# Expert stage of a transformer and Mamba kernel: blocks of 512 rows, both products made as columns

## Chip, core and metric

One NeuronCore of a Trainium2 chip. The metric is the device time of one execution in microseconds (us); of several executions the median counts. All data of the stage changed are fp32.

## What is computed

Two layers over x of shape [2, 2048, 256]: causal attention, a mixture of experts beside a dense "abel" path, a Mamba block and a ternary linear layer. The change touches the mixture of experts alone:

```python
xn = (x - mu) * jax.lax.rsqrt(var + EPS) * ln_g + ln_b          # 4096 rows of 256
logits = xn @ gate_w_moe + gate_b_moe                           # E = 8 experts
tw, ti = jax.lax.top_k(logits, 2)
tw = jax.nn.softmax(tw, axis=-1)
h = gelu(einsum('bsd,edf->besf', xn, w1) + b1)                  # 256 -> 1024
eo = einsum('besf,efd->besd', h, w2) + b2                       # 1024 -> 256
moe = einsum('besd,bse->bsd', eo, wdense)                       # wdense: tw at the two chosen experts
```

The kernel computes only the two chosen experts of each row, 8192 (row, expert) pairs.

## The kernel before

One program for the five engines, in five stages. At the end of a stage each engine drains and waits until all five have arrived (`stage_end`, line 458). Stage 1 projects q, k, v, the abel path and the gate. VectorE then counts the pairs of each expert (lines 1440 to 1467) and gives each pair a slot: each expert's slots begin at a multiple of P = 128. `eid` and `eidi` hold the expert of each of the NBLK = 72 blocks. Stage 2 is attention in 8 periods (groups of heads); in each period GpSimd also scatters 512 rows, twice each, into `expert_in` in DRAM (`scatter`), which SyncE (SP) has filled with zeros before (line 604). Stage 3 is the expert stage, stage 4 gathers each row's two results from `expert_out` and makes x1 and the ternary layer, stage 5 is the Mamba scan.

Stage 3, per block of 128 rows:
- SP loads the rows (`load_block`, L628) and stores the result (`store_block`, L632). The weights of all eight experts lie in SBUF: W1 (L609) is loaded early in stage 2, W2 (L618) half before stage 2's last period and half at the stage's start, b2b (L639) at the stage's start. `load_rows` is L567; the store of attention rows is L579.
- TensorE transposes the rows (`rows_in`, L1984). In `hidden` the columns xgT are the stationary operand and W1 of the block's expert (a value_load of `eidi` gives it) streams, 512 columns per product; a bias product with a row mask `pcur` in front adds b1 (GpSimd copies pcur, L821). `turn` (L2005) transposes hg eight times, and `down` multiplies the columns hT, stationary, with W2, 256 columns per product. All matmuls stand on the helper's line L1752. The order of a turn of the loop is hidden(j), rows_in(j+1), down(j-1), turn(j).
- ScalarE makes xgT with the norm's scale and bias (`columns`, L1103) and the gelu of 1024 columns (L1110).
- VectorE copies the turned columns to hT (`turned`, L1549) and makes the result rows with bias and their dot product with rwb (`result`, L1556 to L1559).

The block loops of all engines are hardware loops over pairs of blocks. The main code of TensorE's:

```python
with pe.Fori(0, NBLK // 2 - 1) as i:
    for par in (1, 0):
        j = i * 2 + (2 - par)
        hidden(j, par)
        rows_in(j + 1, 1 - par)
        down(j - 1, 1 - par)
        turn(j, par)
```

Of the kernel before, what the change touches and what calls it, by code (L numbers as in the profile page):

```python
# [40 lines left out]
HG = 4  # L41
# [18 lines left out]
TOPK = 2  # L60


NBLK = TOPK * NT + E
# [134 lines left out]
def build(nc, x, aw, ab, pw, pb, ln_g, ln_b, abel_w, abel_b, gate_w, gate_b, w1, b1, w2, b2, gens, gens_t,  # L198
          mix_w, mix_b, in_wt, conv_w, conv_b, xp_wt, dt_wt, dt_b, a_log, dd, out_wt, tern_wt, alpha, tern_b, out):
    with ExitStack() as ctx:  # L200
# [32 lines left out]
        xs_d = dram("expert_in", [NBLK * P, D])  # L233
        ys_d = dram("expert_out", [NBLK * P, YW])
# [33 lines left out]
        b3 = sb("b3", [P, DF // 2], BF16, at=m0)  # L268
        pickb = sb("pickb", [P, NBLK], BF16, at=m0)
        rid = sb("rid", [P, 4], I32, at=m0)  # L270
        pcur = sb("pcur", [P, 2], BF16, at=m0)
        rof = sb("rof", [P, 4], at=m0)
# [50 lines left out]
        W1 = sb("W1", [P, E, KD, DF], at=mw)  # L323
# [10 lines left out]
        sb("gap", [P, 56], at=m2)  # L334
# [5 lines left out]
        n3 = sb("n3", [HG * TPC, CPB, 3, P], BF16, at=m2)  # L340
        nr = sb("nr", [HG * TPC, P], at=m2)
        zero = sb("zero", [P, 1, D], at=m2)
        bt, br = Pt[:, 0, :], Pt[:, 1, :]
# [128 lines left out]
        def _(sp):  # L472
# [95 lines left out]

            def period(g, par, plan, base, more, stack):
                load_rows(g)  # L570
                if more:
                    sp.wait_ge(s_vg, g + 1)
                    load_v(g + 1)
                for r, u in enumerate(ring_of(plan)):
# [14 lines left out]
            sp.wait_ge(s_bz, 1)  # L589
            for j in range(2):  # L590
                for a in range(3):
                    sp.dma_start(bt[32 * j + E * a:32 * j + E * a + E, :], b1[:, j * CH:(j + 1) * CH]).then_inc(s_b, 16)

# [9 lines left out]
            for c in range(NBLK // 8):  # L603
                sp.dma_start(rows(xs_d)[:, c * 8:(c + 1) * 8, :], zero[:, :, :].broadcast_to([P, 8, D])).then_inc(s_zd, 16)
# [3 lines left out]
            for e in range(E):  # L608
                sp.dma_start(W1[:, e, :, :], w1[e, :, :].rearrange("(k p) f -> p k f", p=P)).then_inc(s_ew, 16)  # L609
# [6 lines left out]
            def load_w2(experts):  # L616
                for e in experts:
                    sp.dma_start(W2[:, e, :, :], w2[e, :, :].rearrange("(k p) f -> p k f", p=P)).then_inc(s_ew2, 16)  # L618

            sp.wait_ge(s_pv, (NG - 1) * STEPS + 2)  # L620
            load_w2(range(1, 5))
            period(NG - 1, 1, LAST_PLAN, NM + (NG - 1) * NR, False, False)
            sp.wait_ge(s_aod, 16 * (NG * CPB + 1))
# [3 lines left out]
            def load_block(i, par):  # L627
                sp.dma_start(xg[:, par, :], xs_d[ds(i * P, P), :]).then_inc(s_xg[par], 16)  # L628

            def store_block(i, par):  # L630
                sp.wait_ge(s_yb, i + 2)
                sp.dma_start(ys_d[ds(i * P, P), :], yb[:, par, :]).then_inc(s_ys[par], 16)  # L632

            sp.sem_inc(s_ys[0], 16)
            sp.sem_inc(s_ys[1], 16)
            load_block(0, 0)
            load_block(1, 1)
            load_w2((0, 5, 6, 7))
            sp.dma_start(b2b[:, :, :], b2.rearrange("(a e) n -> a e n", a=1).broadcast_to([P, E, D])).then_inc(s_b, 16)  # L639
            sp.wait_ge(s_tp, 1)  # L640
            load_block(2, 0)
            with sp.Fori(0, NBLK // 2 - 2) as i:
                for par in range(2):
                    sp.wait_ge(s_tp, i * 2 + (par + 2))
                    load_block(i * 2 + (par + 3), 1 - par)
                    store_block(i * 2 + par, par)
            sp.wait_ge(s_tp, NBLK - 2)
            load_block(NBLK - 1, 1)
            store_block(NBLK - 4, 0)
            store_block(NBLK - 3, 1)  # L650
            store_block(NBLK - 2, 0)
            store_block(NBLK - 1, 1)
            for par in range(2):
                sp.wait_ge(s_ys[par], 16 * (NBLK // 2 + 1))
# [56 lines left out]
        def _(pool):  # L711
# [84 lines left out]
            pool.wait_ge(s_zd, 16 * (NBLK // 8))  # L796
# [21 lines left out]
            def expert_rows(i, par):  # L818

                pool.wait_ge(s_hid, i + 1)  # L820
                pool.tensor_copy(pcur[0:64, par:par + 1], pickb[0:64, ds(i, 1)]).then_inc(s_pick, 1)  # L821

            with pool.Fori(0, NBLK // 2) as i:
                for par in range(2):
                    expert_rows(i * 2 + par, par)
# [126 lines left out]
        def _(act):  # L952
# [142 lines left out]
            act.sem_inc(s_xgT, 1)  # L1095
            act.sem_inc(s_gelu, 2)

            def columns(i, par):

                act.wait_ge(s_tp, i + 1)  # L1100
                act.wait_ge(s_hid, i + 1)
                for k in range(KD):
                    ins = act.activation(xgT[:, par, k, :], ps[:, 6, k * P:(k + 1) * P], ACT.Identity,  # L1103
                                         bias=lng[:, 1, k:k + 1], scale=lng[:, 0, k:k + 1])
                ins.then_inc(s_xgT, 1)

            def gelu(i, par):
                act.wait_ge(s_hid, i + 3)
                act.wait_ge(s_turn, i + 1)
                act.activation(hg[:, par, :], ps[:, 2 * par:2 * par + 2, :].rearrange("p a n -> p (a n)"), ACT.Gelu).then_inc(s_gelu, 1)  # L1110

            columns(0, 0)
            gelu(0, 0)
            columns(1, 1)
            with act.Fori(0, NBLK // 2 - 1) as i:
                for par in (1, 0):
                    j = i * 2 + (2 - par)
                    gelu(j, par)
                    columns(j + 1, 1 - par)
            gelu(NBLK - 1, 1)  # L1120
# [203 lines left out]
        def _(dve):  # L1324
# [121 lines left out]
            dv.link(dve.tensor_scalar(exi[:, 0, :], run[:, :, NT - 1], float(P - 1), None, ALU.add))  # L1446
            dv.link(dve.tensor_single_scalar(exi[:, 1, :], exi[:, 0, :], P.bit_length() - 1, ALU.logical_shift_right))
# [3 lines left out]
            dv.link(dve.tensor_scalar(ex[:, 3, :], ex[:, 2, :], float(P), None, ALU.mult))  # L1451
# [56 lines left out]
            def expert_biases():  # L1508

                h = slice(0, 64)  # L1510
                dve.wait_ge(s_b, 6 * 16)
                dve.wait_ge(s_bz, 2)
                dv.mark(dve.tensor_single_scalar(rid[:, 1:2], rid[:, 0:1], E - 1, ALU.bitwise_and))
                dv.link(dve.tensor_single_scalar(rid[:, 2:3], rid[:, 0:1], 31, ALU.bitwise_and))
                dv.mark(dve.tensor_copy(rof[:, 0:1], rid[:, 1:2]))
                dv.mark(dve.tensor_scalar(rof[:, 1:2], rid[:, 2:3], float(E), -1.0, ALU.is_ge, ALU.mult))
                dv.link(dve.tensor_scalar(rof[:, 2:3], rid[:, 2:3], float(2 * E), -1.0, ALU.is_ge, ALU.mult))
                dv.mark(dve.tensor_scalar(pickb[:, :], eid[:, :], rof[:, 0:1], None, ALU.is_equal))
                for a in (1, 2):
                    dv.link(dve.tensor_copy(b3[h, :], (bt, br)[a - 1][h, :]))  # L1520
                    dv.link(dve.scalar_tensor_tensor(out=br[h, :], in0=b3[h, :], scalar=rof[h, a:a + 1], in1=(bt, br)[a - 1][h, :],
# [771 lines left out]
```

## Time and profile before

| | |
|---|---|
| median of 3 runs | 3248.08 us (3248.04 to 3249.59) |
| the profiled execution | 3248.33 us, its span in the trace 3246.6 us |
| mean granted clock of TensorE | 0.931 of full speed |
| busy share of the span | TensorE 88%, VectorE 65%, ScalarE 44%, GpSimd 39% |
| the expert stage in the trace | from about 1383 to 2019.5 us |
| moved by DMA | 176.37 MB, mean 54 GB/s |

Times in the trace count from the start of the span. "PE" is TensorE's matmul stream, "PEld" its weight loads (they overlap PE), DVE is VectorE, ACT ScalarE, POOL GpSimd, SPq SyncE's sequencer with its DMA issues. Matmuls are pipelined: the duration of one is longer than the step from one to the next, so the steps are read from start times or from sums over many. "Idle before" names how long the engine idled and what ended it; "issue" is time in which it waited for nothing that the profile shows.

### The profile page before, as it was taken

The page shows a single profiled execution, that of the slowest core. Times are in us where ns is not written, and L with a number is a line of the kernel's source. Part 1 is how long each engine was busy: PE and PEld are TensorE (multiplying, and loading weights), DVE is VectorE, ACT ScalarE, POOL GpSimd, SP SyncE. Part 2 cuts the span into 40 slices and gives each one's busy share as a digit, 9 for nine tenths or more (in the row PEclk, how much of TensorE's full clock was granted, in tenths as well). Part 3 has the DMA queues.
Part 4 walks back from the last instruction along what each step waited for, and adds up shares of the span by engine and source line. Part 5 has one row for each costly group of instructions (what it writes and reads, how often), then busy time and mean ns, then how long its engine had stood idle before and what let it go on. Part 6 is the DMA issues. An engine that isn't in the chain of part 4 may idle for free.

```text
span 3246.6 us, 44876 instructions
## 1 busy us (share of the span) xinstructions
PE 2866.4 (88%) x14054; PEld 1312.8 (40%) x14055; DVE 2118.9 (65%) x2956; ACT 1441.0 (44%) x2500; POOL 1274.6 (39%) x1473
## 2 busy tenths in 40 slices
PE   6888888898888988889999998788899899999976
PEld 4555423233233232256666665663222232232222
DVE  7776576676666766022222222554999999999997
ACT  4521456565565655711212121425445545545442
POOL 3330122111221112200000001845888888898885
PEclk9999999898898988989999999888899899998988
DMA  6783404313132132031111112630000000000000
GB/s 208 205 158 117 131 16 69 50 27 58 30 59 47 27 48 69 25 92 29 32 31 31 31 31 57 221 122 7 1 14 20 1 20 20 1 20 13 1 13 20
DMA packets 175049, 176.37 MB, mean 54 GB/s; under 512 B 50666, under 2 KB 151533, under 8 KB 174765
## 3 DMA queue, kind: packets, MB, share of 16 engines
q1 hardware_dynamic: 168748, 157.52, 19.6%
q0 software_dynamic: 6144, 16.82, 1.6%
q8 instruction: 92, 1.51, 0.2%
q14 instruction: 65, 0.52, 0.1%
HBM read 100.46 MB, written 73.83 MB: 54 GB/s over the span
## 4 chain that ended last, share of the span: by engine, by line
PE 53%; DVE 17%; issue 9%; POOL 9%; ACT 4%; DMA 2%; another core or an unknown queue 1%; SPq 1%; POOLq 0%; DVEq 0%; ACTq 0%
PE ps L1752 50%; DVE hh L1718 6%; POOL Ch L934 5%; DVE mp L1479 5%; DVE ps L1705 2%; PE ps L2005 2%; DMA qk<-qk_parts 1%; ACT Pt L1084 1%; DVE tl L1695 1%; ACT dA L1264 1%; POOL dt L900 1%; POOL dtx L894 1%; PE ps L1953 1%; POOL dtx L903 1%
## 5 line engine op out<-in xcount | busy, mean ns | idle before, releaser
L1479 DVE TENSOR_REDUCE mp<-ps 128x1 f32<-128x1024 f32 (+7 forms) x768 | 669.3, 909 | 287.5 <-PE ps L1752 260.0
L1084 ACT ACTIVATE Pt<-ps 128x512 f32<-128x512 f32 (+3 forms) x1280 | 611.7, 539 | 386.5 <-PE ps L1752 356.0
L1752 PE MATMUL ps<-qk 99*128 99x512 bf16 (+7 forms) x2560 | 646.1, 364 | 114.1 <-DVE mp L1479 62.8
L934 POOL TENSOR_TENSOR Ch<-hh,Cb 128x1024 f32<-128x1024 f32 x256 | 603.3, 2359 | 40.9 <-DVE hh L1718 40.9
L792 POOL TENSOR_SCALAR_AFFINE_SELECT Pt<-Pt 128x128 f32<-128x128 f32 x512 | 146.5, 292 | 904.0 <-ACT Pt L1084 896.8
L1718 DVE TENSOR_TENSOR_SCAN hh<-dA,hst,ps 128x512 f32<-128x512 f32 x384 | 473.0, 1262 | 0.0
L1752 PEld LDWEIGHTS ps<-qk 99*128 99x128 bf16 (+1 forms) x2560 | 214.0, 100 | 582.0 <-DVE mp L1479 216.6
L1264 ACT ACTIVATE dA<-ps 128x1024 f32<-128x1024 f32 x256 | 261.6, 1022 | 356.4 <-PE ps L1752 356.0
L1752 PE MATMUL ps<-dtx,pick 32*128 32x512 f32 x1024 | 325.0, 685 | 74.3 <-DVE hh L1718 73.5
L1705 DVE TENSOR_TENSOR ps<-ps,Bb 128x512 f32<-128x512 f32 x512 | 325.6, 681 | 28.4 <-PE ps L1752 28.0
L1752 PE MATMUL ps<-dt,WA 32*128 32x512 f32 x1024 | 321.0, 705 | 15.6 <-ACT dA L1264 14.6
L1752 PE MATMUL ps<-Pt,vg 128*32 128x512 f32 (+3 forms) x2560 | 320.7, 575 | 1.8 <-POOL Pt L792 1.8
L1556 DVE TENSOR_TENSOR yb<-ps,b2b 128x256 f32<-128x256 f32 x72 | 30.6, 425 | 436.6 <-issue 424.7
L1110 ACT ACTIVATE hg<-ps 128x1024 f32<-128x1024 f32 x72 | 73.7, 1023 | 491.1 <-PE ps L1752 491.1
L1752 PE MATMUL ps<-W,xgT 128*128 x576 | 270.8, 614 | 0.0
L1752 PE MATMUL ps<-W,hT 128*128 x1152 | 262.3, 381 | 2.5 <-DVE hT L1549 2.5
L821 POOL COPY pcur<-pickb 64x1 bf16 x72 | 12.9, 179 | 594.1 <-PE ps L1752 588.4
L1752 PEld LDWEIGHTS ps<-W,hT 128*128 128x128 f32 x1152 | 214.5, 191 | 29.8 <-issue 3.2
L1752 PEld LDWEIGHTS ps<-dtx,pick 32*128 32x128 f32 x1024 | 90.6, 198 | 269.6 <-DVE hh L1718 201.1
L1752 PE MATMUL ps<-Ch,fold 128*32 128x512 f32 x1024 | 154.4, 679 | 5.4 <-DVE hh L1718 5.0
L1752 PEld LDWEIGHTS ps<-W,xgT 128*128 128x128 f32 x576 | 105.2, 193 | 122.7 <-issue 122.7
L1718 DVE TENSOR_TENSOR_SCAN hh<-dA,ps 128x512 f32<-128x512 f32 x128 | 149.9, 1203 | 0.7 <-ACT dA L1264 0.7
(306 smaller groups left out, 3526.0 us busy)
## 6 DMA issues: line engine op xcount, KB each, us to landing
qk<-qk_parts SPq DMA_DIRECT2D x192, 128.0 KB, 5.7
W<-in_L_ffn_w SPq DMA_DIRECT2D x16, 1024.0 KB, 10.8
qk_parts<-q SPq DMA_DIRECT2D x32, 384.0 KB, 3.0
expert_out<-yb SPq DMA_DIRECT2D x72, 128.5 KB, 2.5
expert_in<-zero SPq DMA_DIRECT2D x9, 1024.0 KB, 10.4
xg<-expert_in SPq DMA_DIRECT2D x72, 128.0 KB, 2.7
X<-in_L_attn_x SPq DMA_DIRECT2D x2, 2048.0 KB, 10.2
x_rows<-x2h SPq DMA_DIRECT2D x8, 512.0 KB, 5.9
```

Source lines behind the costliest of these rows:

```text
L792: pool.affine_select(out=t, in_=t, compare_op=ALU.is_ge, fill=0.0, base=0, pattern=[[1, P]], channel_multiplier=-1).then_inc(s_tri, 1)
L894: pool.tensor_tensor(p, p, t, ALU.mult).then_inc(s_poly, 1)
L900: pool.tensor_tensor(dt[:, par, d, :], dt[:, par, d, :], tl[:, d, :], ALU.add).then_inc(s_dt, 1)
L934: pool.tensor_tensor(Ch[:, k % 6, :, :], hh[:, k % HRING, :, :], Cb[:, par:par + 1, :].broadcast_to([P, 2, CH]), ALU.mult).then_inc(s_Ch, 1)
L1084: act.activation(Pt[:, n % PRING, q0:CH], ps[:, 4 + n % SRING, q0:CH], ACT.Exp, scale=SCALE).then_inc(s_exp, 1)
L1110: act.activation(hg[:, par, :], ps[:, 2 * par:2 * par + 2, :].rearrange("p a n -> p (a n)"), ACT.Gelu).then_inc(s_gelu, 1)
L1264: act.activation(dA[:, k % ARING, :, :], ps[:, 0:2, :], ACT.Exp).then_inc(s_dA, 1)
L1479: dve.tensor_reduce(mp[:, qc, h, t % TPC, k0 // 1024:k0 // 1024 + 1], slot[:, 0:n], AX.X, ALU.max).then_inc(s_free, 1)
L1705: dve.tensor_tensor(b, b, Bb[:, par, :], ALU.mult).then_inc(s_Bu, 1)
L1718: ins = dve.tensor_tensor_scan(hh[:, k % HRING, a, :], dA[:, k % ARING, a, :], ps[:, 2 + 2 * (k % 2) + a, :], start, ALU.mult, ALU.add)
L1752: return pe.matmul(o, lhsT, rhs, start=start, stop=stop, **kw)
L2005: last = pe.transpose(ps[:, 4 + f // 4, f % 4 * P:(f % 4 + 1) * P], hg[:, par, f * P:(f + 1) * P], idf[:, :])
```

## The change

Blocks are of CH = 512 rows, each expert's slots begin at a multiple of 512, and there are NBLK = (2 x 4096 + 8 x 511) // 512 = 23 of them. The host lays w1, w2, b1 and b2 of an expert side by side (a rearrangement only), and SP loads them for each block, 2.1 MB (4106 values for each of 128 partitions), into a ring of three. Both products have the weights as the stationary operand and the rows' columns streaming, 512 each: `hidden` makes 128 hidden features of 512 rows per two calls, ScalarE's gelu adds b1 as its bias and writes hT directly, `down` makes yT in two banks, VectorE adds b2, and `rows_out` transposes yT back to rows. The transposes of hg, the bias products, pcur, pickb, b3, expert_biases, W1, W2 and b2b are gone. The loops of stage 3 are unrolled. The zero fill is of 23 x 512 rows. The first two row blocks are loaded ahead of stage 2's last store, and SP waits for the attention rows' stores at the end of stage 3, not of stage 2. Some tiles move in SBUF.

```diff
-NBLK = TOPK * NT + E
+NBLK = (TOPK * T + E * (CH - 1)) // CH
+WRING = 3
+EW = KD * DF + KF * D + KF + KD
...
-        W1 = sb("W1", [P, E, KD, DF], at=mw)
+        we = sb("we", [P, WRING, EW], at=mw)
+        xg = sb("xg", [P, 2, TPC, D], at=mw)
...
+            def load_block(i, par):
+                sp.dma_start(xg[:, par, :, :], rows(xs_d)[:, i * TPC:(i + 1) * TPC, :]).then_inc(s_xg[par], 16)
...
+                    if not more and r == len(steps) - 1:
+                        sp.wait_ge(s_sent, NG + 1)
+                        load_block(0, 0)
+                        load_block(1, 1)
...
-            for c in range(NBLK // 8):
-                sp.dma_start(rows(xs_d)[:, c * 8:(c + 1) * 8, :], zero[:, :, :].broadcast_to([P, 8, D])).then_inc(s_zd, 16)
+            for c in range(NBLK):
+                sp.dma_start(rows(xs_d)[:, c * TPC:(c + 1) * TPC, :], zero[:, :, :].broadcast_to(BIG)).then_inc(s_zd, 16)
...
+            def load_experts(i):
+
+                e = sp.value_load(eidi[0:1, i:i + 1], min_val=0, max_val=E - 1)
+                sp.dma_start(we[:, i % WRING, :], experts[ds(e, 1), :, :].rearrange("a p n -> (a p) n")).then_inc(s_we[i % WRING], 16)
+
+            for i in range(WRING):
+                load_experts(i)
...
+            def store_block(i, par):
+                sp.wait_ge(s_yb, 2 * i + 2)
+                sp.dma_start(rows(ys_d)[:, i * TPC:(i + 1) * TPC, :], yb[:, par, :, :]).then_inc(s_ys[par], 16)
+
+            for i in range(NBLK):
+                if i + 2 < NBLK:
+                    sp.wait_ge(s_tp, 2 * i + 2)
+                    load_block(i + 2, i % 2)
+                if i and i + 2 < NBLK:
+                    sp.wait_ge(s_hT, 2 * i)
+                    load_experts(i + 2)
+                if i:
+                    store_block(i - 1, (i - 1) % 2)
...
+            def columns(i, k):
+
+                act.wait_ge(s_tp, 2 * i + k + 1)
+                act.activation(xgT[:, k, :], ps[:, 5 + k, :], ACT.Identity,
+                               bias=lng[:, 1, k:k + 1], scale=lng[:, 0, k:k + 1]).then_inc(s_xgT, 1)
+
+            def gelu(i, f):
+                act.wait_ge(s_hid, i * KF + f + 1)
+                act.activation(hT[:, f, :], ps[:, (i * KF + f) % 3, :], ACT.Gelu, bias=b1[:, i % WRING, f:f + 1]).then_inc(s_gelu, 1)
...
+            def biased_columns(i):
+
                 dve.wait_ge(s_dn, i + 1)
+                for k in range(KD):
+                    dve.tensor_scalar(yT[:, k, :], ps[:, 3 + k, :], b2[:, i % WRING, k:k + 1], None, ALU.add).then_inc(s_hT, 1)
+
+            def result(i, h):
+
+                par, own = i % 2, slice(2 * h, 2 * h + 2)
+                dve.wait_ge(s_turn, 2 * i + h + 1)
+                if i > 1:
+                    dve.wait_ge(s_ys[par], 16 * (i // 2))
+                dve.tensor_copy(yb[:, par, own, 0:D], ps[:, 7, :].rearrange("p (t n) -> p t n", n=D)).then_inc(s_yr, 1)
+                dve.wait_ge(s_yr, 2 * i + h + 1)
+                dv.link(dve.tensor_tensor(yp[:, :, :], yb[:, par, own, 0:D],
+                                          rwb[:, :].rearrange("p (a n) -> p a n", a=1).broadcast_to([P, 2, D]), ALU.mult))
+                dve.tensor_reduce(yb[:, par, own, D], yp[:, :, :], AX.X, ALU.add).then_inc(s_yb, 1)
...
+            def hidden(i, f):
+
+                n = i * KF + f
+                if f == 0:
+                    pe.wait_ge(s_we[i % WRING], i // WRING * 16 + 16)
+                    pe.wait_ge(s_xgT, 2 * i + 2)
+                if n > 2:
+                    pe.wait_ge(s_gelu, n - 2)
                 for k in range(KD):
+                    last = mm(ps[:, n % 3, :], w1[:, i % WRING, k, f * P:(f + 1) * P], xgT[:, k, :], k == 0, k == KD - 1)
+                last.then_inc(s_hid, 1)
+
+            def down(i, f):
+                if f == 0 and i:
+                    pe.wait_ge(s_hT, 2 * i)
+                pe.wait_ge(s_gelu, i * KF + f + 1)
+                for k in range(KD):
+                    last = mm(ps[:, 3 + k, :], w2[:, i % WRING, f, k * P:(k + 1) * P], hT[:, f, :], f == 0, f == KF - 1)
+                if f == KF - 1:
+                    last.then_inc(s_dn, 1)
+
+            def rows_out(i, h):
+
+                pe.wait_ge(s_hT, 2 * i + 2)
+                if 2 * i + h:
+                    pe.wait_ge(s_yr, 2 * i + h)
+                for t in range(2):
                     for k in range(KD):
+                        last = pe.transpose(ps[:, 7, t * D + k * P:t * D + (k + 1) * P],
+                                            yT[:, k, (2 * h + t) * P:(2 * h + t + 1) * P], idf[:, :])
+                last.then_inc(s_turn, 1)
+
+            for k in range(KD):
+                rows_in(0, k)
+            for i in range(NBLK):
                 for f in range(KF):
+                    hidden(i, f)
+                    if i and f in (3, 6):
+                        rows_out(i - 1, f // 6)
                 for f in range(KF):
+                    down(i, f)
+                    if i + 1 < NBLK and f in (1, 3):
+                        rows_in(i + 1, f // 3)
+            for h in range(2):
+                rows_out(NBLK - 1, h)
```

## Rows read from the trace of the kernel before

**Rows 1.** The page: span, and the chain that ended last, by engine.
```profile
span 3246.6 us, 44876 instructions
...
PE 53%; DVE 17%; issue 9%; POOL 9%; ACT 4%; DMA 2%; another core or an unknown queue 1%; SPq 1%; POOLq 0%; DVEq 0%; ACTq 0%
```

**Rows 2.** Groups, 1386 to 2016 us: names, count | busy us, mean ns | idle before.
```profile
L1752 PE MATMUL ps<-W,xgT 128*128 x576 | 270.8, 614 | 0.0
L1752 PE MATMUL ps<-W,hT 128*128 x1152 | 262.3, 381 | 2.5 <-DVE hT L1549 2.5
...
L2005 PE MATMUL ps<-idf,hg 128*128 128x128 f32 x576 | 74.7, 273 | 0.9 <-ACT hg L1110 0.9
```

**Rows 3.** Windows: stretch, us, busy by engine (instructions), TensorE's granted clock, DMA share, GB/s.
```profile
1390.00:1393.00 3.00, 3.00 (x5) 1.18 (x4) 0.00 (x0) 0.00 (x0) 0.00 (x0) 0.52 1.08 353
...
1401.13:1998.69 597.56, 597.53 (x2520) 398.57 (x2521) 166.97 (x277) 120.43 (x210) 12.37 (x69) 1.00 0.14 31
```

**Rows 4.** Timeline of TensorE, one period: start, duration, instructions merged.
```profile
1708.76 1.04 PE L2005 MATMUL ps<-idf,hg 128*128 128x128 f32 x8
...
1709.73 0.39 PE L1752 MATMUL ps<-b,pcur 24*128 24x512 bf16 x2
...
1710.05 3.70 PE L1752 MATMUL ps<-W,xgT 128*128 x8
...
1710.58 0.19 PEld L1752 LDWEIGHTS ps<-W,xgT 128*128 128x128 f32 x1 [0.24 <-issue]
...
1713.16 0.14 PEld L1984 LDWEIGHTS ps<-idf,xg 128*128 128x128 f32 x1 [0.24 <-issue]
...
1713.58 0.38 PE L1984 MATMUL ps<-idf,xg 128*128 128x128 f32 x2
...
1713.69 3.32 PEld L1752 LDWEIGHTS ps<-W,hT 128*128 128x128 f32 x16
1713.80 3.62 PE L1752 MATMUL ps<-W,hT 128*128 x16
...
1717.26 1.04 PE L2005 MATMUL ps<-idf,hg 128*128 128x128 f32 x8
```

**Rows 5.** Timeline, attention's end and the first block of the expert stage.
```profile
1381.31 0.42 DVE L1505 TENSOR_TENSOR ao<-ps,rec 128x256 f32<-128x256 f32 x1
1381.76 0.37 SPq L579 DMA_DIRECT2D attn_rows<-ao  x1
...
1386.72 0.66 PE L1984 MATMUL ps<-idf,xg 128*128 128x128 f32 x2 [5.81 <-DMA xg<-expert_in]
...
1388.81 5.71 PE L1752 MATMUL ps<-W,xgT 128*128 x8
```

**Rows 6.** Timeline, last block of the expert stage and the start of stage 4.
```profile
2009.56 5.40 PE L1752 MATMUL ps<-W,hT 128*128 x16 [2.52 <-DVE hT L1549]
...
2016.66 0.42 DVE L1559 TENSOR_REDUCE yb<-yp 128x1 f32<-128x256 f32 x1
2019.50 0.42 ACT L1126 ACTIVATE tq<-tw 128x256 f32<-128x256 f32 x1 [15.73 <-SPq L460]
```

**Rows 7.** Groups of one form, whole span: operations on 128 x 512 fp32 like the added ones.
```profile
L1007 ACT ACTIVATE qf<-ps,bqk 128x512 f32<-128x512 f32 x32 | 22.0, 687 | 66.8 <-DVE q L1398 35.5 <-PE ps L1752 31.3
...
L1390 DVE TENSOR_SCALAR x2c<-ps,lng 128x512 f32<-128x512 f32 x16 | 12.1, 801 | 6.6 <-PE ps L1849 6.6
...
L1528 DVE TENSOR_TENSOR gt<-rot,mixw 128x512 f32<-128x512 f32 x1 | 0.7, 693 | 16.0 <-ACT rot L1066 16.0
```

**Rows 8.** DMA issues: KB each, median us from issue to landing.
```profile
v_rows<-Vc SPq DMA_DIRECT2D x8, 512.0 KB, 3.0
...
x2g<-x_rows SPq DMA_DIRECT2D x8, 512.0 KB, 12.1
```

**Rows 9.** Waits, 190 to 1385 us: engine waiting <- releaser: us, times, longest.
```profile
PE ps L1752 <- DMA qk<-qk_parts: 22.5, 6, 4.0
```

**Rows 10.** Groups of one form, VectorE, 190 to 204 us: the table of experts.
```profile
L1464 DVE SCALAR_TENSOR_TENSOR eid<-blk,ex,eid 128x72 f32<-128x72 f32 x8 | 2.4, 294 | 0.3
```

More of the change, by code:

```diff
@@ L333, in build @@
         mn = sb("mn", [P, CPB, HG * TPC], at=m2)
-        sb("gap", [P, 56], at=m2)
+        n3 = sb("n3", [HG * TPC, CPB, 3, P], BF16, at=m2)
+        nr = sb("nr", [HG * TPC, P], at=m2)
+        zero = sb("zero", [P, 1, D], at=m2)
+        sb("gap", [P, 920], at=m2)
         qk0 = sb("qk0", [P, 2, HG, S], BF16, at=m2)
@@ L573, in period @@
                     load_v(g + 1)
[L574 removed]
+                steps = ring_of(plan)
+                for r, u in enumerate(steps):
+                    if not more and r == len(steps) - 1:
+                        sp.wait_ge(s_sent, NG + 1)
+                        load_block(0, 0)
+                        load_block(1, 1)
                     if u[0] == "turn":
@@ L614, in _ @@
             period(NG - 2, 0, FULL_PLAN, NM + (NG - 2) * NR, True, False)
[L616 to L621, printed above, removed]
-            period(NG - 1, 1, LAST_PLAN, NM + (NG - 1) * NR, False, False)
-            sp.wait_ge(s_aod, 16 * (NG * CPB + 1))
-            stage_end(sp, 2)
@@ L640, in _ @@
[L640 to L651, printed above, removed]
@@ L652, in _ @@
-            store_block(NBLK - 1, 1)
+            period(NG - 1, 1, LAST_PLAN, NM + (NG - 1) * NR, False, False)
+            stage_end(sp, 2)
+            def store_block(i, par):
[10 more added lines that the diff above has]
+                    store_block(i - 1, (i - 1) % 2)
@@ L653, in _ @@
+            store_block(NBLK - 1, (NBLK - 1) % 2)
+            sp.wait_ge(s_aod, 16 * (NG * CPB + 1))
             for par in range(2):
-                sp.wait_ge(s_ys[par], 16 * (NBLK // 2 + 1))
+                sp.wait_ge(s_ys[par], 16 * ((NBLK + 1 - par) // 2))
             stage_end(sp, 3)
@@ L795, in _ @@
             spread(0, 0)
-            pool.wait_ge(s_zd, 16 * (NBLK // 8))
+            pool.wait_ge(s_zd, 16 * NBLK)
             with pool.Fori(0, NG // 2 - 1) as i:
@@ L815, in _ @@
             stage_end(pool, 2)
[L818 to L825, printed above, removed]
             stage_end(pool, 3)
@@ L1092, in _ @@
             stage_end(act, 2)
[L1095 to L1120, printed above, removed]
+            def columns(i, k):
[6 more added lines that the diff above has]
+            for k in range(KD):
+                columns(0, k)
+            for i in range(NBLK):
+                for f in range(KF):
+                    gelu(i, f)
+                if i + 1 < NBLK:
+                    for k in range(KD):
+                        columns(i + 1, k)
             stage_end(act, 3)
@@ L1445, in _ @@
             dv.settle()
-            dv.link(dve.tensor_scalar(exi[:, 0, :], run[:, :, NT - 1], float(P - 1), None, ALU.add))
-            dv.link(dve.tensor_single_scalar(exi[:, 1, :], exi[:, 0, :], P.bit_length() - 1, ALU.logical_shift_right))
+            dv.link(dve.tensor_scalar(exi[:, 0, :], run[:, :, NT - 1], float(CH - 1), None, ALU.add))
+            dv.link(dve.tensor_single_scalar(exi[:, 1, :], exi[:, 0, :], CH.bit_length() - 1, ALU.logical_shift_right))
             dv.link(dve.tensor_copy(ex[:, 0, :], exi[:, 1, :]))
@@ L1506, in ring @@
                         dve.wait_ge(s_free, base + (r + 1))
[L1508 to L1521, printed above, removed]
-                                                     op0=ALU.mult, op1=ALU.add))
-                dve.tensor_copy(b3[h, :], br[h, :]).then_inc(s_pick, 1)
             ring(0, None, 0, FIRST_PLAN)
-            expert_biases()
             dve.wait_ge(s_fev, 2)
@@ L1573, in _ @@
+            dv.straight()
+            for i in range(NBLK):
+                biased_columns(i)
+                for h in range(2):
+                    result(i, h)
             stage_end(dve, 3)
@@ L1987, in hidden @@
-            def hidden(i, par):
-                e = expert_of(i)
-                pe.wait_ge(s_xgT, i + 2)
-                pe.wait_ge(s_gelu, i + 1)
-                pe.wait_ge(s_pick, i + 2)
-                for j in range(2):
-                    r = slice(32 * j, 32 * j + 3 * E)
-                    mm(ps[:, 2 * par + j, :], pcur[r, par:par + 1].broadcast_to([3 * E, P]), b3[r, :], True, False, tile_position=(32 * j, 0))
-                for j in range(2):
-                    o = ps[:, 2 * par + j, :]
-                    for k in range(KD):
-                        last = mm(o, xgT[:, par, k, :], W1[:, ds(e, 1), k, j * 512:(j + 1) * 512], False, k == KD - 1)
-                last.then_inc(s_hid, 1)
@@ L2001, in turn @@
-            def turn(i, par):
-                pe.wait_ge(s_gelu, i + 3)
-                pe.wait_ge(s_hT, i + 1)
-                for f in range(KF):
-                    last = pe.transpose(ps[:, 4 + f // 4, f % 4 * P:(f % 4 + 1) * P], hg[:, par, f * P:(f + 1) * P], idf[:, :])
-                last.then_inc(s_turn, 1)
-            def down(i, par):
-                e = expert_of(i)
-                pe.wait_ge(s_hT, i + 2)
-                pe.wait_ge(s_yr, i + 1)
-                for f in range(KF):
-                    last = mm(ps[:, 7, 0:D], hT[:, par, f, :], W2[:, ds(e, 1), f, :], f == 0, f == KF - 1)
-                last.then_inc(s_dn, 1)
@@ L2016, in _ @@
-            rows_in(0, 0)
-            hidden(0, 0)
-            rows_in(1, 1)
-            turn(0, 0)
-            pe.wait_ge(s_ew2, E * 16)
-            with pe.Fori(0, NBLK // 2 - 1) as i:
-                for par in (1, 0):
-                    j = i * 2 + (2 - par)
-                    hidden(j, par)
-                    rows_in(j + 1, 1 - par)
-                    down(j - 1, 1 - par)
-                    turn(j, par)
-            hidden(NBLK - 1, 1)
-            down(NBLK - 2, 0)
-            turn(NBLK - 1, 1)
@@ L2031, in _, with rows_in @@
-            down(NBLK - 1, 1)
+            def rows_in(i, k):
+                pe.wait_ge(s_xg[i % 2], i // 2 * 16 + 16)
+                if i:
+                    pe.wait_ge(s_xgT, 2 * i)
+                for t in range(TPC):
+                    last = pe.transpose(ps[:, 5 + k, t * P:(t + 1) * P], xg[:, i % 2, t, k * P:(k + 1) * P], idf[:, :])
+                last.then_inc(s_tp, 1)
+            def hidden(i, f):
[5 more added lines that the diff above has]
+                    pe.wait_ge(s_gelu, n - 2)
+                for k in range(KD):
+                    last = mm(ps[:, n % 3, :], w1[:, i % WRING, k, f * P:(f + 1) * P], xgT[:, k, :], k == 0, k == KD - 1)
+                last.then_inc(s_hid, 1)
@@ new lines, in _ @@
+            for k in range(KD):
+                rows_in(0, k)
+            for i in range(NBLK):
+                for f in range(KF):
+                    hidden(i, f)
+                    if i and f in (3, 6):
+                        rows_out(i - 1, f // 6)
+                for f in range(KF):
+                    down(i, f)
+                    if i + 1 < NBLK and f in (1, 3):
+                        rows_in(i + 1, f // 3)
+            for h in range(2):
+                rows_out(NBLK - 1, h)
@@ L2281 @@
         laid[name] = _np.asarray(inputs[source]).T
+    by_tile = [_np.asarray(inputs[f"L0_ffn_{n}"]).reshape(E, a, P, -1).transpose(0, 2, 1, 3).reshape(E, P, -1)
+               for n, a in (("w1", KD), ("w2", KF), ("b1", KF), ("b2", KD))]
+    laid["experts"] = _np.concatenate(by_tile, axis=2)
     laid["x_proj_transposed"] = _np.roll(laid["x_proj_transposed"], -RANK, axis=1)
```

100 lines of the change are left out of this document (16 added, 84 removed).

## The prediction

> **What bounds the kernel now.** I read the page first [rows 1]: TensorE is busy 88% of the span and holds 53% of the chain that ended last. That is a mean over five stages, so next came the groups of instructions of the expert stage alone [rows 2]. The two expert products dominate, and almost nothing waited: 2.5 us for VectorE's hT once, 0.9 us for the gelu once. Then the windows [rows 3]: between the second block and the last, TensorE was busy 597.53 of 597.56 us, at the full clock of 2.4 GHz. 70 periods lie there, from hidden(1) at 1401.13 to hidden(71) at 1998.69, so 8.54 us each, 8.50 once the clock is up. This stage is bound by TensorE's instruction stream, and by nothing else. What counts is how many columns stream and what surrounds them.
>
> **One block of 128 rows** [rows 4]: eight transposes of hg from 1708.76 to 1709.73 (0.97, so 0.121 each); two bias products 0.32; the hidden product, eight instructions, 3.53; two transposes of xg 0.22 (0.107 each); the second product, 16 instructions, 3.46. Sum 8.50. Each fp32 product of the code is two instructions (576 and 1152 for 288 and 576 calls). With 512 columns one takes 0.43 (weight loads from 1710.58 to 1713.16 are six steps), with 256 columns 3.46/16 = 0.216. So a column costs 0.84 ns at either width. The 16 weight loads of the second product last 3.32, 0.2075 each. In front of the 512-column products the load is finished and then waits ("issue" in the rows' idle part is that). Waits that are already met leave no bubble either: the transposes of xg, the second product and hg's transposes each stand behind waits and follow at once.
>
> **The change, part by part.**
>
> 1. The padding. Today 72 blocks of 128 rows are 9216 rows for 8192 routed ones. After it 23 blocks of 512 are 11776 rows, 28% more, and no block is skipped.
>
> 2. The products. A block of 512 has 16 hidden calls and 16 second ones, all 512 columns wide: 64 instructions by 0.43 = 27.52 us. "Weights standing" does not drop a load that costs anything: a load for each instruction stays, and today's loads are hidden.
>
> 3. The transposes. hg's eight per 128 rows go, with the bias products: (0.97 + 0.32) x 72 = 93 us. Eight of xg stay per 512 rows and eight of yT are new: 16 x 0.121 = 1.94. One block is 29.46 us, 23 are 677.6 against 72 x 8.50 = 612. Bounds: all at the lowest readings (one 512-column pass at 2.4 GHz is 0.4267, a transpose 0.107) 29.0; with 0.1 at each of the four places where transposes break the products (3.53 against 8 x 0.43 shows 0.1 at such a change) 29.9. Over 23 blocks that is -10 and +10 us.
>
> 4. The other engines beside it. ScalarE per block: eight gelus and two column copies, 0.69 each by the nearest row with a bias [rows 7], 6.9 of 29.5 us; the gelu of a bank has 1.72 us per turn and three banks. VectorE: two tensor_scalar by 0.80, and twice copy, product and sum by 0.69 [rows 7], 5.7 us. Both hidden; if that cover went, TensorE would show waits for s_gelu or s_hT. GpSimd's 72 copies of pcur and the value_loads of TensorE and VectorE go; they were beside the stream, so nothing.
>
> 5. The transfers. SP gets per block a value_load, a 2.1 MB load of weights, 512 KB in and 514 KB out. The weights of block i+2 are asked for once down(i-1) is evicted, two blocks (58 us) before hidden(i+2). 512 KB took 3.0 us in one row and 12.1 in the slowest [rows 8]; four times the slowest is 48 us, still under 58. Cost nothing. They stand on SP ahead of store_block(i-1), whose yb has two blocks' time. In the attention stage SP loses six bias loads, eight of W1 and four of W2, and gains three block loads, nine zero fills become 23 (11.8 MB for 9.4), and the two xg loads stand before the last attn store, which waits for VectorE anyway. SP has slack there: nothing. The one place where attention waits for a transfer is 22.5 us in six waits for qk [rows 9]; zero to 22.5 could come back. I take zero, since the loads removed are asked for in the first group and after the last stack, while those waits lie between.
>
> 6. The stage's start. Before: VectorE's last ao at 1381.31 + 0.42 = 1381.73, the first transposes at 1386.72 (SP waited for the attn rows, then xg had to land), the hidden product at 1388.81 [rows 5]. It ran at 1.2 GHz there (clock 0.52 from 1390 to 1393 [rows 3]), and hidden(1) began only at 1401.13, behind the load of W2. After: xg and weights lie ready and SP no longer waits, so the transposes start at 1382.4 (ao store issued until 1382.13, plus 0.3), and eight of them and two copies of 0.69 put hidden at 1385.0. For the half clock I add 2.0 us: today's first eight hidden instructions took 5.71 [rows 5] where a later block's took 3.70 [rows 4]. Bounds: 0, if the short pause does not drop the clock, and 3.0.
>
> 7. The stream. 677.6 less the first xg and the last yT transposes (1.94): 675.7. The last product ends at 1385.0 + 675.7 + 2.0 = 2062.7.
>
> 8. The end. Today: the last products start at 2009.56 and take 5.40, so they end at 2014.96; the last VectorE work ends at 2017.08, and stage 4 starts at 2019.50 [rows 6], 2.4 later for a store of 128 KB. After: two tensor_scalar (1.6), four transposes (0.5), then copy, product and sum twice (4.1), with 0.5 for the handovers: 6.7. The store of 514 KB takes 2.9 by the median row of 512 KB (bounds 2.4 and 6). Stage 4 starts at 2062.7 + 6.7 + 2.9 = 2072.3, 52.8 after today's 2019.5.
>
> 9. The table of experts. eid is 23 wide, not 72, on the chain that ends stage 1: eight operations of 0.294 [rows 10] shrink by at most 0.09 each. -0.5. The removed expert_biases lie in VectorE's wait for rot: nothing.
>
> **Sum**: 52.8 - 0.5 = +52.3 on the profiled execution's own 3248.33 (its span 3246.6 and 1.7 around it), which is 0.25 above the median of the runs shown. That gives 3300.6; from the median it is 3300.4. I forecast 3301.
>
> **Two rules of the Trainium skill.** The trace has 0.84 ns a column at 256 and 512 wide, so widening the second product saves nothing per column [rows 4]. The Trainium skill, "TensorE: Matmul & The Clock Gate", section "Back-to-back issue gap", gives about 131 ns per load-and-product pair of 512 columns against 81 for 128, by which the wide calls would be cheap. The 512-column instructions of this kernel took 0.43, so by that rule the trace disagrees; it is rival A.
> The clock stood at 1.00 through the steady part [rows 3]. The same page's table under "Why this matters for your kernels" advises to pad a thin M below 512, since the clock gate would oscillate otherwise. There is no oscillation here to cure, so it would add nothing to the sum.
>
> **Rivals.**
> A, faster: wide calls overlap. Place: the 64 products of a block. Price: down to the weight load alone, 0.2075 instead of 0.43, saves 64 x 0.2225 x 23 = 327 us, so 2973. It decides once an instruction is below 0.43 - 52.3/(64 x 23) = 0.394. For it: nothing but the larger share of wide calls. Against: hidden is 512 wide today and takes 0.43. Chance 0.02; another 0.01 for anything else that ends below 3241.
> B, slower than forecast: new waits in the block. The gelu handover cost 0.9 and VectorE's hT 2.5 when uncovered [rows 2]. Once per block these are 21 to 57 us more, 3322 to 3358. Against it: part 4's shares. Chance 0.08.
> C, less slower: attention gains its 22.5 us of waits for qk [rows 9], since W1 and W2 no longer pass. 3278. Against it: the times at which they pass. Chance 0.07.
> D, it does not do what it says: were the empty blocks skipped, 8192 rows would need at least 16 blocks, and some 18 to 20 with the experts' remainders: 3 to 5 times 29.46 less, 3153 to 3212. The diff's loops run over NBLK with no condition, so I give it nothing.
>
> **How the numbers follow.** The forecast has 0.82. Its own bounds: stream -10 and +10, clock -2 and +1, store and end -1 and +3, so 3288 to 3315. The range goes a little towards both rivals, 3284 to 3320, and leaves out C, B and A, 0.18. A measurement of this kernel can tell about 0.2%, 6.5 us, from no change. C, B and the forecast are all slower by more than that: 0.97. Faster 0.02, same 0.01.
>
> **What would show it.** In the changed profile: TensorE busy over 99% of the steady stage at clock 1.00; 64 x 23 = 1472 products at 0.43 steps; a period near 29.5; 368 transposes at 0.12; hidden(0) near 1385; stage 4 from about 2072. A period under 27.2 (64 x 0.394 and 1.94) would make it A, rows of "PE waits for ACT hT" or "for DVE yT" in each block B, an attention stage shorter by over 10 us C. It is wrong if the steady period falls outside 29.0 to 29.9.

## The result and the profile after

The changed kernel takes 3295.28 us (median of 4 runs, 3294.17 to 3297.62), the kernel before 3248.06 (4 runs). The ratio is 1.0146, 95% interval 1.0128 to 1.0163: 47 us slower. The profiled execution took 3295.70 us, its span is 3294.0.

The page of the changed kernel: span, busy time, the chain by engine, and the issues of the new loads (KB each, median us to landing).

```profile
span 3294.0 us, 39729 instructions
...
PE 2921.2 (89%) x13302; PEld 1217.1 (37%) x13302; DVE 2069.7 (63%) x2840; ACT 1479.7 (45%) x2514; POOL 1261.3 (38%) x1399
...
PE 53%; DVE 18%; issue 9%; POOL 8%; ACT 4%; DMA 1%; another core or an unknown queue 1%; SPq 0%; POOLq 0%; DVEq 0%; ACTq 0%
...
we<-in_experts SPq DMA_DIRECT2D x23, 2053.0 KB, 7.8
...
expert_out<-yb SPq DMA_DIRECT2D x23, 514.0 KB, 3.4
...
xg<-expert_in SPq DMA_DIRECT2D x23, 512.0 KB, 3.8
```

The groups of the expert stage, which answer to [rows 2], from the answer for 1382 to 2066 us:

```profile
L1693 PE MATMUL ps<-xgT,we 128*128 128x512 f32 x736 | 328.7, 595 | 1.0 <-ACT xgT L1074 1.0
L1693 PE MATMUL ps<-hT,we 128*128 128x512 f32 x736 | 326.9, 593 | 0.0
...
L1079 ACT ACTIVATE hT<-ps,we 128x512 f32<-128x512 f32 x184 | 126.4, 687 | 359.4 <-PE ps L1693 359.4
...
L1495 DVE TENSOR_SCALAR yT<-ps,we 128x512 f32<-128x512 f32 x46 | 32.4, 746 | 347.1 <-PE ps L1693 347.1
...
L1917 PE MATMUL ps<-idf,xg 128*128 128x128 f32 x184 | 28.4, 280 | 3.2 <-POOLq L457 3.2
L1948 PE MATMUL ps<-idf,yT 128*128 128x128 f32 x184 | 27.7, 273 | 2.4 <-DVE yT L1495 1.5 <-DVE yb L1503 0.9
```

TensorE waited for the other engines only at the two ends of the stage: 3.2 us until the stage opened, 1.0 for the first xgT, 2.4 for the last rows. Set against [rows 2], the two products took 270.8 + 262.3 = 533 us before and take 656 now. hg's 74.7 us of transposes are gone, and the bias products with them (0.32 us a block of 128 rows); yT's 27.7 have come.

The window from the first instruction of the second product to the start of the last block's second product, 22 blocks (columns as in [rows 3]):

```profile
1401.00:2043.88 642.88, 642.88 (x1762) 302.41 (x1760) 121.57 (x176) 155.11 (x220) 0.00 (x0) 1.00 0.28 99
```

TensorE is busy all of it, at the full clock, and a block takes 642.88/22 = 29.22 us. Four blocks before took 34.0. But the kernel now runs 23 x 4 = 92 tiles of 128 rows, not 72.

The timeline of one block on TensorE, to be read beside [rows 4]:

```profile
1707.81 7.03 PE L1693 MATMUL ps<-xgT,we 128*128 128x512 f32 x16
1714.68 0.60 PE L1948 MATMUL ps<-idf,yT 128*128 128x128 f32 x4
1715.11 5.32 PE L1693 MATMUL ps<-xgT,we 128*128 128x512 f32 x12
1720.27 0.60 PE L1948 MATMUL ps<-idf,yT 128*128 128x128 f32 x4
...
1722.42 3.60 PE L1693 MATMUL ps<-hT,we 128*128 128x512 f32 x8
1725.86 0.60 PE L1917 MATMUL ps<-idf,xg 128*128 128x128 f32 x4
1726.29 3.60 PE L1693 MATMUL ps<-hT,we 128*128 128x512 f32 x8
```

16 instructions start within 6.87 us (1707.81 to 1714.68), so 0.429 each; four transposes take 0.43, 0.107 each. 64 x 0.429 + 16 x 0.107 = 29.2.

The start and the end of the stage, beside [rows 5] and [rows 6]:

```profile
1380.14 0.38 SPq L584 DMA_DIRECT2D attn_rows<-ao  x1
1382.51 1.57 PEld L1917 LDWEIGHTS ps<-idf,xg 128*128 128x128 f32 x8 [3.62 <-POOLq L457]
...
1385.44 7.11 PE L1693 MATMUL ps<-xgT,we 128*128 128x512 f32 x12 [0.96 <-ACT xgT L1074]
...
2057.82 1.41 DVE L1495 TENSOR_SCALAR yT<-ps,we 128x512 f32<-128x512 f32 x2 [13.31 <-PE ps L1693]
...
2063.47 0.69 DVE L1507 TENSOR_REDUCE yb<-yp 128x2 f32<-128x512 f32 x1
2067.74 0.42 ACT L1094 ACTIVATE tq<-tw 128x256 f32<-128x256 f32 x1 [22.97 <-SPq L457]
```

Stage 4 starts at 2067.74 instead of 2019.50, 48.2 us later. What follows takes 1226.3 us, before 1227.1. So the whole loss lies in front of 2067.74, and attention ended 1.6 us earlier than before. It is in the expert stage.

### The profile page after: what moved, and what is told of

Read it like the earlier page. It is cut to its first block, busy times and chain, and to the rows that moved or that the text cites. A ratio compares the mean times of both kernels' runs of the same rounds, so it can differ in the third digit from the quotient of the medians.

```text
span 3294.0 us, 39729 instructions
## 1 busy us (share of the span) xinstructions
PE 2921.2 (89%) x13302; PEld 1217.1 (37%) x13302; DVE 2069.7 (63%) x2840; ACT 1479.7 (45%) x2514; POOL 1261.3 (38%) x1399
## 4 chain that ended last, share of the span: by engine, by line
PE 53%; DVE 18%; issue 9%; POOL 8%; ACT 4%; DMA 1%; another core or an unknown queue 1%; SPq 0%; POOLq 0%; DVEq 0%; ACTq 0%
PE ps L1693 51%; DVE hh L1659 7%; POOL Ch L910 5%; DVE mp L1447 5%; DVE ps L1646 2%; DMA qk<-qk_parts 1%; ACT Pt L1060 1%; DVE tl L1636 1%; PE ps L1917 1%; PE ps L1948 1%; POOL dt L876 1%; POOL dtx L870 1%; PE ps L1894 1%; POOL dtx L879 1%
## 5 line engine op out<-in xcount | busy, mean ns | idle before, releaser
L1693 PE MATMUL ps<-dt,WA 32*128 32x512 f32 x1024 | 322.5, 708 | 16.3 <-ACT dA L1232 15.4
L809 POOL DMA_INDIRECT yg<-expert_out,slot x64 | 62.1, 970 | 709.3 <-SPq L457 690.9
L1693 PE MATMUL ps<-xgT,we 128*128 128x512 f32 x736 | 328.7, 595 | 1.0 <-ACT xgT L1074 1.0
L1693 PE MATMUL ps<-hT,we 128*128 128x512 f32 x736 | 326.9, 593 | 0.0
L1079 ACT ACTIVATE hT<-ps,we 128x512 f32<-128x512 f32 x184 | 126.4, 687 | 359.4 <-PE ps L1693 359.4
L1495 DVE TENSOR_SCALAR yT<-ps,we 128x512 f32<-128x512 f32 x46 | 32.4, 746 | 347.1 <-PE ps L1693 347.1
L1693 PEld LDWEIGHTS ps<-xgT,we 128*128 128x128 f32 x736 | 137.3, 191 | 156.6 <-issue 156.6
L1693 PEld LDWEIGHTS ps<-hT,we 128*128 128x128 f32 x736 | 136.7, 191 | 154.7 <-issue 154.7
L1503 DVE COPY yb<-ps 128x512 f32<-128x512 f32 x46 | 31.8, 692 | 206.2 <-PE ps L1948 206.2
```

Of the source, the lines that this page charges most:

```text
L809: pool.indirect_dma_start(yg[:, c % DEEP, t, k, :], None, ys_d[:, :], bass.IndirectOffsetOnAxis(ap=slot[:, i, k:k + 1], axis=0)).then_inc( ...
L1079: act.activation(hT[:, f, :], ps[:, (i * KF + f) % 3, :], ACT.Gelu, bias=b1[:, i % WRING, f:f + 1]).then_inc(s_gelu, 1)
L1693: return pe.matmul(o, lhsT, rhs, start=start, stop=stop, **kw)
```

## The experiments

Each run is compared with the kernel before on its own chip, whose medians were 3251.05, 3243.77 and 3244.02 us in the three groups of runs. Times across groups differ by up to 7 us for that reason.

In the expectations, theory S says that the columns streamed set the stage's time; W says that the number of instructions and weight loads does, whatever their width; D says that the transfer of the weights is no longer hidden (another D than the prediction's, which is about skipped blocks).

**How long one block is, and what an empty block costs.**

```diff
-NBLK = (TOPK * T + E * (CH - 1)) // CH
+NBLK = 20
```

> The changed kernel with 20 blocks instead of 23: the routing of these inputs fills exactly 20 blocks of 512, so the three left out hold no rows (the result is complete for these inputs, not for all). Theory S, an empty block costs what a full one does: 3 x 29.2 = 88 us less, 3208 us. If empty blocks were cheap, 3295.

Measured: 3211.97 us, one run, against 3243.77. The first and last starts of the products of the hT group, from the answers on the tile ps, of the changed kernel and then of this one:

```profile
L1693 PE MATMUL ps<-hT,we x736: 592/593/596, 1401.0 to 2057.2; 128*128 128x512 f32 x184
```
```profile
L1693 PE MATMUL ps<-hT,we x640: 592/592/595, 1402.7 to 1971.2; 128*128 128x512 f32 x160
```

656.2 us against 568.5: 87.7 less for three blocks, 29.2 each. An empty block costs what a full one does. Three blocks of padding alone are more than the 47 us lost. The span shrank by 83.8 us only (3294.0 to 3210.2): in this execution the expert stage began 1.6 us later and what follows it took 2.2 longer.

**The size of the block.** Only the rows per block change, to 256 here and to 128 in two further runs; the weights stay the stationary operand.

```diff
-NBLK = (TOPK * T + E * (CH - 1)) // CH
+BR = 256
+BT = BR // P
+RT = min(2, BT)
+NH = BT // RT
+NBLK = (TOPK * T + E * (BR - 1)) // BR
...
-                    last = mm(ps[:, n % 3, :], w1[:, i % WRING, k, f * P:(f + 1) * P], xgT[:, k, :], k == 0, k == KD - 1)
+                    last = mm(ps[:, n % 3, 0:BR], w1[:, i % WRING, k, f * P:(f + 1) * P], xgT[:, k, 0:BR], k == 0, k == KD - 1)
...
```

> The changed kernel with blocks of 256 rows (39 blocks, 9984 rows) and nothing else changed. Theory S, the stream of columns sets the stage: a block is 64 instructions by 0.216 us and eight transposes by 0.107, so 14.68 us, and 39 are 572 against 672 us now: 3295 - 100, and 2 less for a smaller last store, so 3193 us, 1.7% under the kernel before. Rival W, the number of weight loads and instructions sets it and their width does not: 39 x 64 x 0.43 = 1073 us, so about 3700. Rival D, the weights' transfer is no longer hidden, now that 2.1 MB are due every 14.7 us with 7.8 from issue to landing: the period rises above 14.7 and the first product of a block waits for a DMA; if the transfer took the whole period up to 18 us, 3320.

Measured: 3197.65 us, ratio 0.9834 (0.9819 to 0.9849). A block took 14.70 us, read from two starts of its yT transposes, and TensorE waited for nothing between 1390 and 1900 us:

```profile
1700.23 0.60 PE L1952 MATMUL ps<-idf,yT 128*128 128x128 f32 x4
...
1714.93 0.60 PE L1952 MATMUL ps<-idf,yT 128*128 128x128 f32 x4
```

Theory S holds: the period was expected at 14.68, the total at 3193, and this chip runs the kernel before 3 us slower than the one of the changed kernel. W is out by 500 us, and D too: the weights' loads stay hidden.

> The changed kernel with blocks of 128 rows (71 blocks, 9088 rows, fewer than the kernel before streams). Theory S with the weight load as a floor: an instruction of 128 columns would need 0.107 us but its weight load takes 0.2075, so a block is 64 x 0.2075 + 4 x 0.107 = 13.7 us and the stage 973 us: 3596 us. If the loads were free beside the stream (columns alone), 71 x (64 x 0.108 + 0.43) = 521 us: 3144.

Measured: 3160.86 us in one run. That is 17 us above the value that I had given for free weight loads (3144), and far from the one with a floor of 0.2075 (3596). A second set:

> The kernel with blocks of 128 rows and both products as columns, once more and timed against the kernel before: it was 3161 us in its one run against 3251, so a ratio of 0.972 (0.970 to 0.975). If that single run was an accident of its chip, the ratio lies elsewhere.

Measured: 3156.97 us, ratio 0.9728 (0.9713 to 0.9742), as expected. One window of the first run, and one group of its timeline:

```profile
1600.00:1700.00 100.00, 100.00 (x899) 100.00 (x898) 24.88 (x67) 50.12 (x130) 0.00 (x0) 1.00 0.92 313
```
```profile
1701.15 0.38 PE L1952 MATMUL ps<-idf,yT 128*128 128x128 f32 x2
...
1701.26 1.87 PEld L1697 LDWEIGHTS ps<-xgT,we 128*128 128x128 f32 x16
1701.37 1.95 PE L1697 MATMUL ps<-xgT,we 128*128 128x128 f32 x16
...
1703.05 0.97 PEld L1697 LDWEIGHTS ps<-hT,we 128*128 128x128 f32 x8
1703.16 1.06 PE L1697 MATMUL ps<-hT,we 128*128 128x128 f32 x8
...
1708.74 0.38 PE L1952 MATMUL ps<-idf,yT 128*128 128x128 f32 x2
```

Weight loads and products are both busy 100 of 100 us. 16 products start within 1.79 us (1701.37 to 1703.16), 0.112 each. A load and a product thus pass together every 0.112 us. That is 0.004 above the 0.108 that the expectation took, and 71 x 64 x 0.004 is 18 us, which accounts for the 17 us above 3144. The 0.2075 of [rows 4] was the pace of the 256-column products that stood between the loads, not the price of a load. The Trainium skill, "TensorE: Matmul & The Clock Gate", section "LDWEIGHTS (loading the stationary operand)", gives columns divided by 1.2 in ns for a load, so 107 for 128 columns. This run agrees as far as it can tell: with a product beside it, a load takes 112 ns at most.

The narrow calls are not quite as cheap as the wide ones. From one pair of yT transposes to the next a block took 7.59 us (1701.15 to 1708.74), so 512 rows take 30.4 in four blocks and 29.2 in one of 512. The wide calls save 1.1 us per 512 rows, under 4%.

**The second product as rows again.** hT stands, w2 streams; yT and its transposes go, b2 is added as a row. The hidden product stays as columns.

```diff
-                    last = mm(ps[:, 3 + k, :], w2[:, i % WRING, f, k * P:(k + 1) * P], hT[:, f, :], f == 0, f == KF - 1)
...
+                last = mm(ps[:, (3, 4, 7)[n % 3], 0:D], hT[:, f, t * P:(t + 1) * P], w2[:, i % WRING, f, :], f == 0, f == KF - 1)
...
-                    dve.tensor_scalar(yT[:, k, :], ps[:, 3 + k, :], b2[:, i % WRING, k:k + 1], None, ALU.add).then_inc(s_hT, 1)
...
+                dve.tensor_tensor(y, ps[:, (3, 4, 7)[n % 3], 0:D], b2[:, i % WRING, :], ALU.add).then_inc(s_yr, 1)
```

> Blocks of 512 as in the changed kernel, but the second product is made as rows: hT stationary, w2 streaming with 256 columns, so that yT and its eight transposes per block go and VectorE adds b2 as a row (b2 comes repeated for each partition with the weights). Theory S, columns cost the same at 256 and 512 wide: 8 x 0.107 x 23 = 20 us less, and about 4 less at the end: 3272. Rival W, wide calls with the weights standing are the cheaper ones: no gain or slower, 3295 or more.

Measured: 3272.09 us (3264.06 to 3277.6), ratio 1.0059 (1.0043 to 1.0075). From the first hidden product to the last second one it took 655.5 us (1385.1 to 2040.6), in the changed kernel 671.8 (1385.4 to 2057.2): 16.3 less on TensorE. The transposes of 22 blocks are 8 x 0.107 x 22 = 18.8. The difference is in the calls: 256 columns take 0.216 where half a 512-column call takes 0.2145, and 64 x 23 such steps are 2.2 us. So calls of 512 columns are cheaper than calls of 256, but by less than 1%, and the gain is that of the transposes. W, no gain at all, is out.

> Both edits together: blocks of 256 rows and the second product made as rows. Theory S: 64 x 0.216 + 4 x 0.107 = 14.25 us a block, 39 are 556 against 672: with 5 less at the end 3174 us, 2.3% under the kernel before. Rival W: about 3700. Rival D, the transfer of the weights (2.2 MB every 14.25 us) shows: over 3190 with waits of TensorE for the weights' DMA.

Measured: 3175.04 us, ratio 0.9778 (0.9764 to 0.9791). S holds again. A window:

```profile
1600.00:1700.00 100.00, 100.00 (x478) 87.72 (x478) 18.00 (x43) 34.47 (x70) 0.00 (x0) 1.00 0.57 194
```

> Blocks of 128 rows, hidden made as columns (weights standing), the second product as rows (hT stationary, w2 streaming 256 columns). By the steps measured in the runs so far a block is 32 x 0.112 + 16 x 0.216 + 2 x 0.107 = 7.25 us, 71 are 515 against 540 with both products as columns: 25 us less and some 2 at the end, so 3161 - 27 = 3134 us, 3.4 to 3.6% under the kernel before. Rival D, the transfers become the bound: 2.2 MB of weights and 0.26 MB of rows per 7.25 us are 343 GB/s, and the run with both as columns moved 313. If 313 is the ceiling, a block takes 7.95 us, TensorE waits for the weights' DMA and the time is 3185 us or more.

Measured: 3135.93 us (3129.79 to 3137.38), ratio 0.9658 (0.9644 to 0.9671), the fastest version of all, 108 us under the kernel before. The window and a group each of its hidden and its second product:

```profile
1600.00:1700.00 100.00, 100.00 (x690) 92.91 (x689) 16.72 (x40) 53.30 (x139) 0.00 (x0) 1.00 0.98 344
```
```profile
1700.15 3.73 PE L1690 MATMUL ps<-xgT,we 128*128 128x128 f32 x32
...
1703.72 1.03 PE L1690 MATMUL ps<-we,hT 128*128 128x256 f32 x4
...
1707.40 0.83 PE L1690 MATMUL ps<-xgT,we 128*128 128x128 f32 x6
```

32 hidden instructions in 3.57 us are 0.112 each, and a block takes 7.25 us (1700.15 to 1707.40), as expected. The DMA engines are busy 98% at 344 GB/s, and TensorE still waits for nothing: D did not come true, though only 2% of the engines' time is left.

**The start of the stage.**

```diff
-                    if not more and r == len(steps) - 1:
-                        sp.wait_ge(s_sent, NG + 1)
-                        load_block(0, 0)
-                        load_block(1, 1)
...
+            sp.wait_ge(s_aod, 16 * (NG * CPB + 1))
             stage_end(sp, 2)
+            load_block(0, 0)
+            load_block(1, 1)
...
-            sp.wait_ge(s_aod, 16 * (NG * CPB + 1))
...
```

> The changed kernel with the first two row blocks loaded at the start of stage 3 and SP waiting for the attention rows' stores at the end of stage 2, as in the kernel before. If GpSimd's drain of 5.6 us sets the start (it ends 2.8 us after VectorE's last ao), the wait for the stores costs nothing and only the landing of xg is added: the first transposes come 3.8 to 4.2 us later, 3299 us. If the stores' wait sets the start, as the prediction's step 6 had it, 6 us later or more.

Measured: 3295.76 us, ratio 1.0161 (1.0144 to 1.0178). The intervals of this and of the changed kernel overlap, so the total does not show it. The trace does. Its attention happened to end earlier; counted from the issue of the last attention rows, the first transposes came 6.6 us later (in the changed kernel 2.4) and the first product 9.5 (5.3):

```profile
1376.00 0.37 SPq L580 DMA_DIRECT2D attn_rows<-ao  x1
1378.59 6.36 SPq L567 DMA_DIRECT2D xg<-expert_in  x3
...
1382.61 1.94 PE L1915 MATMUL ps<-idf,xg 128*128 128x128 f32 x8 [7.46 <-DMA xg<-expert_in]
...
1385.52 6.88 PE L1691 MATMUL ps<-xgT,we 128*128 128x512 f32 x10 [0.96 <-ACT xgT L1072]
```

The stage opened 2.6 us after that issue here, with SP waiting for the stores, and 2.4 us after it in the changed kernel without that wait. So the wait for the stores costs 0.2 us at most, and loading xg ahead is worth 4.2 us. In the changed kernel TensorE's wait there is put down to GpSimd's queue ("POOLq" above): in the chain of waits GpSimd's drain takes 5.59 us, up to 1382.47. The same 5.59 us stand in the chain of the kernel before. The changed kernel first, then the one before:

```profile
1376.88 5.59 POOLq L457
1382.47 0.04 issue
```
```profile
1378.74 5.59 POOLq L460
...
1384.51 0.36 SPq L628
```

The other traces bear this out. In the eight whose first transposes wait for nothing but the opening of the stage (the changed kernel and all runs but e_start), they start 5.37 to 5.39 us after the end of GpSimd's last select, in the changed kernel at 1382.51 after 1377.13. From the end of VectorE's last operation it is 2.40 to 2.65 us, a spread more than ten times as wide. So the start follows GpSimd. No run takes the drain away, so what that would save is not measured.

## Why the prediction was right

Forecast 3301 us, measured 3295.3. Sign and range were right, and so was the mechanism that sets the time of the stage, the stream of columns with its padding. One step, the start (6), had its mechanism wrong and came out by luck. Step by step:

| step of the prediction | forecast | measured |
|---|---|---|
| one block in the steady part (steps 2, 3) | 29.46 us, 29.0 to 29.9 | 29.22 |
| TensorE's busy share and clock there | over 99%, 1.00 | 100%, 1.00 |
| first transposes, first product (step 6) | 1382.4, 1385.0 | 1382.51, 1385.44 |
| end of the last product (step 7) | 2062.7 | 2057.8 |
| from there to stage 4 (step 8) | 9.6 | 9.9 |
| start of stage 4 | 2072.3 | 2067.74 |
| table of experts (step 9) | -0.5 | -0.5 |

- Steps 1 to 3 hold, and blocks20, rows256 and down_rows512 show each on its own: padding costs full blocks, the price goes by streamed columns at 256 and 512 wide, and transposes cost what they occupy. The miss of 5 us is almost all in one term. I took a transpose at 0.121, the pace of eight in a row in [rows 4]; they come in fours now and took 0.107, with nothing at the changes. 16 x 0.014 x 23 is 5.2 us. The lower bound had that value.
- Step 5's 11.8 MB of zeros are 12.1 (23 x 512 rows of 1024 bytes); nothing rests on it. Steps 4 and 5, nothing for the other engines and the transfers, hold with room: ScalarE's gelu took 0.687, as its row foretold, and the loads stayed hidden at three and a half times the rate (344 GB/s against 99).
- Step 6 came out within 0.5 us by luck: two errors cancel. The transposes were to start 0.6 us after the issue of the last attention rows, and they started 2.4 after it, because SP's wait for those rows is not what held the start of the stage; GpSimd's drain is, and it stayed. And that issue came at 1380.14, 1.6 us earlier than the 1381.76 on which the step was built. The half clock cost about 1.8 us (12 instructions in 7.11 where 0.43 steps would give 5.3), 2.0 was taken.
- Step 8: the store of 514 KB held the end for 3.5 us after VectorE's last sum. 2.9 was taken, called the median row, but it is the fastest of the 512 KB rows in the trace. VectorE's part took 6.4 instead of 6.7.
- Step 9 holds: from the copy of the block numbers to its last operation the table took 3.38 us before (199.72 to 203.10) and 2.85 now (199.17 to 202.02), and its eight comparisons 2.19 where they took 2.60. It also began 0.55 earlier, but VectorE's first operation of all did so too (8.85 for 9.38). That leaves about 0.5 of attention's 1.6 us. Attention ended between 1376 and 1383 us in the traces of kernels with the same attention code, so this is not clear of that spread.
- Rival A, wide calls overlap, is refuted: 0.429 per instruction in the changed kernel. The figure of the Trainium skill that the prediction quotes for a pair of 512 columns, about 131 ns ("TensorE: Matmul & The Clock Gate", section "Back-to-back issue gap"), does not hold for this kernel's fp32 products. The weight-load price of 0.2075 on which its extreme was built was a misreading as well, as rows128 showed. B is refuted by the groups above, where no block waits; C by the waits themselves: TensorE waited 22.0 us for qk in six waits, where it waited 22.5, and attention ended only 1.6 us sooner.
- What the prediction did not draw out, though its steps 1 and 3 hold both numbers: the change holds a gain and a loss. With blocks of 128 rows it makes the kernel 2.7% faster (rows128). The blocks of 512 turn that into a loss of 1.5%, through 2688 more streamed rows (11776 for the 9088 of 71 blocks). At 7.59 us per 128 rows these are 159 us, of which the wide calls give back 1.1 a block, 26 in all. The 133 that remain are nearly all of the 136 us between the two ratios.

Left open: a loop that skips the empty blocks (three of 23, and three of 71 for these inputs) was not tried.

## What to carry to other kernels

When an engine is busy 100% of a stage, count what it streams, padding included, before and after: columns by their price per column, and each transpose that goes or comes. A larger tile pays only if it saves more per tile than it adds in padding. Here the weight loads and the transfers were hidden at 128 rows already, so blocks of 512 saved under 4% per row and, by rounding each expert up, streamed 30% more rows. When a change bundles several edits, price each alone: the hidden product as columns, with blocks of 128 rows and the second product left as rows, makes the kernel 3.4% faster instead of 1.5% slower.

## What the runs showed of the hardware

- One instruction of an fp32 product took 0.429 us at 512 columns (changed kernel), 0.216 at 256 (down_rows512) and 0.112 at 128 (rows128), each with a weight load of its own in front: 0.838, 0.844 and 0.875 ns a column.
- A load of 128 x 128 fp32 weights and a 128-column fp32 product pass together every 0.112 us, with both busy all of a 100 us window (rows128), although the duration of each load is shown as 0.19 us. A load's duration, or its pace among longer products, is not its price.
- The DMA engines carried 344 GB/s, 98% busy, asked for by SP's queue, while TensorE ran without a wait (down_rows128). A weight load of 2.2 MB then took 10.2 us from issue to landing, where 2.1 MB took 7.8 at 99 GB/s.
- In the chain of waits GpSimd's drain at the end of attention takes 5.59 us before the expert stage opens, in both kernels; in eight traces the stage's first transposes start 5.37 to 5.39 us after the end of GpSimd's last operation.
